# A fused transformer layer on one core: the order of loads, statistics, scatter and copy in the attention rounds

## What was changed

Only the order within a round differs; the work is the same. SyncE spreads the low halves of the queries right after the high ones, ahead of the move of the maxima, and loads H before it stores HR. VectorE makes the first norm's statistics behind the choice of experts, not ahead of the second pair of maxima; it treats the turned maxima before the residual, and the first low weights before the reciprocal of the sums. GpSimd's scatter is cut in two halves, one before and one after the second norm's root, and the first norm's root comes two selections later. ScalarE copies x2 into XR behind the third group of exponentials.

```diff
--- before.py
+++ after.py
@@ -240,22 +240,18 @@
                 for two in range(2):
                     sp.dma_start(dst[2 * slot + two:P:8, :, 0:S], src[:, two, q, :]).then_inc(s["qk_in"], 16)
 
-            def spread_keys(b):
-                keys = KA[:, b % 3]
+            def spread(b, par):
+                keys, queries = KA[:, b % 3], QA[:, par]
                 sp.wait_ge(s["hi_ok"], b + 1)
                 await_(sp, "st_ps", 8 * (b - 2))
                 spread_one(keys, 0, qkh, 1)
                 spread_one(keys, 2, qkh, 1)
                 sp.wait_ge(s["lo_ok"], b + 1)
                 spread_one(keys, 1, qkl, 1)
-
-            def spread_queries(b, par, low):
                 await_(sp, "st_ps", 8 * (b - 1))
-                if low:
-                    spread_one(QA[:, par], 2, qkl, 0)
-                else:
-                    spread_one(QA[:, par], 0, qkh, 0)
-                    spread_one(QA[:, par], 1, qkh, 0)
+                spread_one(queries, 0, qkh, 0)
+                spread_one(queries, 1, qkh, 0)
+                spread_one(queries, 2, qkl, 0)
 
             def move_maxima(b, par):
                 sp.wait_ge(s["mt_ok"], 2 * b + 2)
@@ -287,17 +283,14 @@
                     await_(sp, "h2_out", 32 * (b - 3))
                     load_rows(HR, b - 3, s["hr_in"])
                 if there(b):
-                    spread_keys(b)
-                    spread_queries(b, par, 0)
+                    spread(b, par)
                 if there(b - 1):
                     move_maxima(b - 1, 1 - par)
-                if there(b):
-                    spread_queries(b, par, 1)
-                if there(b - 3):
-                    store_h2(b - 3)
                 if there(b + 2) and there(b):
                     await_(sp, "xn_ok", b + 2)
                     load_rows(H, b + 2, s["h_in"])
+                if there(b - 3):
+                    store_h2(b - 3)
 
             rounds(sp, one)
             sp.wait_ge(s["h2_out"], 32 * NB)
@@ -372,15 +365,16 @@
                 pool.wait_ge(s["gate_step"], 2 * b + 2)
                 nc.gpsimd.tensor_tensor(XR[:, :, 1, D:D + 1], XR[:, :, 0, D:D + 1], ed[:, :, :], ALU.mult).then_inc(s["row_ok"], 1)
 
-            def scatter(b):
-                wait_apart(pool, s["row_ok"], b + 1, s["cleared"])
-                pool.wait_ge(s["x2b_ok"], b + 1)
-                pool.wait_ge(s["slot_ok"], b + 1)
-                for half, n in ((0, P), (1, TAIL)):
-                    for c in range(2):
-                        nc.gpsimd.indirect_dma_start(
-                            out=a["slots"], out_offset=bass.IndirectOffsetOnAxis(ap=slotu[0:n, half, c:c + 1], axis=0),
-                            in_=XR[0:n, half, c, :], in_offset=None).then_inc(s["scattered"], 16)
+            def scatter(b, half):
+                if half == 0:
+                    wait_apart(pool, s["row_ok"], b + 1, s["cleared"])
+                    pool.wait_ge(s["x2b_ok"], b + 1)
+                    pool.wait_ge(s["slot_ok"], b + 1)
+                n = (P, TAIL)[half]
+                for c in range(2):
+                    nc.gpsimd.indirect_dma_start(
+                        out=a["slots"], out_offset=bass.IndirectOffsetOnAxis(ap=slotu[0:n, half, c:c + 1], axis=0),
+                        in_=XR[0:n, half, c, :], in_offset=None).then_inc(s["scattered"], 16)
 
             rsqrt(mv1, rs1, nm1, nb1, "1", 0)
 
@@ -391,18 +385,22 @@
                     select(b - 2, range(2))
                 if there(b):
                     lows(b)
+                if there(b - 2):
+                    select(b - 2, range(2, 4))
                 if there(b + 1) and there(b):
                     rsqrt(mv1, rs1, nm1, nb1, "1", b + 1)
                 if there(b - 2):
-                    select(b - 2, range(2, 6))
+                    select(b - 2, range(4, 6))
                 if there(b - 4):
                     gates(b - 4)
                 if there(b - 2):
                     select_tail(b - 2)
+                if there(b - 4):
+                    scatter(b - 4, 0)
                 if there(b - 3):
                     rsqrt(mv2, rs2, nm2, nb2, "2", b - 3)
                 if there(b - 4):
-                    scatter(b - 4)
+                    scatter(b - 4, 1)
 
 
             rounds(pool, one)
@@ -522,12 +520,10 @@
                     highs(b)
                 if there(b - 2):
                     exps(b - 2, 1)
-                if there(b - 4):
-                    x2_copy(b - 4)
-                if there(b - 2):
                     exps(b - 2, 2)
                 if there(b - 4):
                     gate_exp(b - 4)
+                    x2_copy(b - 4)
                 if there(b + 1) and there(b):
                     xn_apply(b + 1)
                 if there(b - 2):
@@ -687,28 +683,26 @@
                     rotate(b)
                 if there(b - 1):
                     maxima(b - 1, 0)
-                if there(b + 1) and there(b):
-                    norm1_stats(b + 1)
-                if there(b - 1):
                     maxima(b - 1, 1)
                 if there(b - 4):
                     choose(b - 4, link2)
+                if there(b + 1) and there(b):
+                    norm1_stats(b + 1)
                 if there(b - 1):
                     maxima(b - 1, 2)
                     maxima(b - 1, 3)
                 if there(b - 4):
                     place(b - 4, link)
+                if there(b - 1):
+                    maxima_turned(b - 1, 1 - par)
                 if there(b - 3):
                     residual(b - 3, link3)
-                if there(b - 1):
-                    maxima_turned(b - 1, 1 - par)
                 if there(b + 1) and there(b):
                     x_low(b + 1, 1 - par)
-                if there(b - 2):
-                    o_sums(b - 2)
                 if there(b):
                     w_low(b, 0)
                 if there(b - 2):
+                    o_sums(b - 2)
                     o_norm(b - 2)
                 if there(b):
                     w_low(b, 1)
```

## The computation

```python
h = concat([cls, patchify(x) @ W + b, txt], axis=1)       # 16 images, 165 rows of 256, fp32
h = h + attention(layernorm(h), W_qkv, W_o)               # 16 heads of 16, rotary, causal
z = layernorm(h)
logits = z @ router_w                                     # 8 experts, top 2, softmax of the two
e_out = norm(z + gelu(z @ w1 + b1) @ w2 + b2) * gamma + beta   # per chosen expert, hidden 1024
out = h + sum over the two experts of gate * e_out
```

## Where the time went without the edit

| | before |
|---|---|
| time, median of 3 | 790.6 us |
| profiled execution, its own time | 790.88 us |
| its span | 789.2 us |
| TensorE busy (matmul) | 579.8 us, 73% |
| VectorE busy | 478.6 us, 61% |
| GpSimd busy | 430.3 us, 55% |
| ScalarE busy | 349.6 us, 44% |
| granted clock of the span | 0.843 |
| first stage, 260 to 330 us: TensorE, VectorE busy | 48.33 and 50.70 of 70 us |
| second stage, 470 to 780 us: TensorE busy | 283.34 of 310 us |

### Profiler output for the unedited kernel

How to read it: one execution, slowest core, us unless ns; L and a number is a source line. 1 busy time by engine, 2 the same in 40 slices (tenths; PEclk the granted TensorE clock), 3 DMA queues, 4 the chain that set the end, 5 groups by cost and what they waited for, 6 DMA issues and landing times. The chain is left out here.

```text
span 789.2 us, 20832 instructions
## 1 busy us (share of the span) xinstructions
PE 579.8 (73%) x7096; PEld 463.5 (59%) x7097; DVE 478.6 (61%) x1271; ACT 349.6 (44%) x734; POOL 430.3 (55%) x512
## 2 busy tenths in 40 slices
PE   6347688777677766668675103999999999999991
PEld 3234466555455544456453102999889898988771
DVE  1236777877686867687764130566666666764762
ACT  1023454455345455444442101755565456655560
POOL 5023346666777566774765501146656566566653
PEclk9757787788788788897786555999999999999996
DMA  6332433234444234443211148023323332233311
GB/s 208 100 86 67 122 110 103 74 102 116 115 121 109 69 94 115 115 119 103 56 47 45 33 126 256 5 40 55 52 44 42 52 53 42 34 42 49 43 22 20
DMA packets 77181, 63.26 MB, mean 80 GB/s; under 512 B 38967, under 2 KB 72200, under 8 KB 76712
## 3 DMA queue, kind: packets, MB, share of 16 engines
q1 hardware_dynamic: 49128, 27.22, 13.3%
q0 software_dynamic: 14224, 11.95, 10.1%
q10 hardware_dynamic: 13744, 22.95, 9.3%
HBM read 36.28 MB, written 17.54 MB: 68 GB/s over the span
## 5 line engine op out<-in xcount | busy, mean ns | idle before, releaser
L1102 PE MATMUL HP<-xh,W1H 128*128 128x256 f16 (+1 forms) x464 | 119.8, 260 | 1.6 <-DVE xl L1253 0.8
L1103 PE MATMUL HP<-xl,W1H 128*128 128x256 f16 (+1 forms) x464 | 118.8, 258 | 0.0
L1104 PE MATMUL HP<-xh,W1L 128*128 128x256 f16 (+1 forms) x464 | 118.8, 258 | 0.0
L381 POOL DMA_INDIRECT slots<-XR,slotu x64 | 94.1, 1470 | 29.1 <-issue 28.5
L1117 PE MATMUL OP<-W2H,hh 128*128 x392 | 106.8, 273 | 0.3 <-issue 0.2
L1119 PE MATMUL OP<-W2H,hl 128*128 x392 | 106.8, 273 | 0.0
L1118 PE MATMUL OP<-W2L,hh 128*128 x392 | 106.8, 273 | 0.0
L1342 POOL TENSOR_TENSOR xb<-X,b2s 128x512 f32<-128x512 f32 (+1 forms) x29 | 30.1, 1040 | 125.4 <-DVE r L1272 99.0
L1161 ACT ACTIVATE hf<-HP,b1s 128x256 f32<-128x256 f32 (+1 forms) x232 | 88.3, 431 | 22.8 <-PE HP L1104 22.8
L1264 DVE TENSOR_TENSOR hl<-hf,hh 128x512 f16<-128x512 f32 (+1 forms) x116 | 72.6, 634 | 28.6 <-ACT hh L1171 28.2
L1354 POOL DMA_INDIRECT out<-y,du x49 | 81.4, 1661 | 13.1 <-issue 11.5
(11 more groups left out here) (194 smaller groups left out, 1556.7 us busy)
## 6 DMA issues: line engine op xcount, KB each, us to landing
stg<-in_w ACTq DMA_DIRECT2D x32, 512.0 KB, 6.5
X<-slots SPq DMA_DIRECT2D x20, 258.0 KB, 2.7
KA<-qkhl SPq DMA_DIRECT2D x96, 41.2 KB
QA<-qkhl SPq DMA_DIRECT2D x96, 41.2 KB
out<-HR SPq DMA_DIRECT2D x16, 128.0 KB
W2L<-in_patch_t SPq DMA_DIRECT2D x6, 288.0 KB, 8.5
H<-in_txt SPq DMA_DIRECT2D x16, 91.0 KB
HR<-in_txt SPq DMA_DIRECT2D x16, 91.0 KB
```

Source lines behind the costliest of these rows:

```text
L381: nc.gpsimd.indirect_dma_start(out=a["slots"], out_offset=bass.IndirectOffsetOnAxis(ap=slotu[0:n, half, c:c + 1], axis=0), in_=XR[0:n, hal ...
L1102: mm(out, wh, xh[:, par, k, 0:n], start=(k == 0), stop=False)
L1103: mm(out, wh, xl[:, par, k, 0:n], start=False, stop=False)
L1104: ins = mm(out, wl, xh[:, par, k, 0:n], start=False, stop=(k == KD - 1))
```

## Expected

No engine is full; a loop of waits bounds the first-stage round of about 23.5 us. Of 2.1 us and 2 us, less new waits, it took 2.6 us times 13, 34 us off 790.6: 757 us, between 734 and 782.

## Measured

New time over old: 0.9557, so faster.

| | before | after |
|---|---|---|
| time, median | 790.89 us (4 runs) | 755.12 us (4 runs, 751.42 to 762.41) |
| ratio, 95% interval | | 0.9557 [0.9475, 0.964] |
| span of the profiled execution | 789.2 us | 760.7 us |
| granted clock of the span | 0.843 | 0.859 |
| mean round, fifth to fifteenth turning of the maxima | 23.6 us | 22.0 us |

The account below looks back on a forecast made before the run.

Parts of the forecast that it names:

- The first term: VectorE, first stage: second pair of maxima starts at 305.96 though scores were there at 303.8; 2.1 us a round, partly recoverable.
- The second: TensorE, first stage: low queries issued 2 us earlier cut its wait for QA from 3 us to about 1.
- The earlier load of H: SyncE asks for H before the store, about 2.5 us earlier; with the statistics moved, VectorE's 2.91 us wait goes.
- the other side: Later root delays x2's normalisation; last store holds HR's load and the keys: 1 us a round gives 804 us; slower, chance 0.05.
- The scatter in halves: GpSimd puts half its scatter, 3.1 us, into 2.02 us idle before the second root; rotation no longer queues; no gain priced.
- Parts of it turn into other waits: Of the 2.1 us and 2 us a round, part becomes other waits, so 2.6 us a round is taken.
- the one named: VectorE's wait for TensorE's last scores, 2.00 us, given as an example of where part of the gain would go.
- The later second root: GpSimd's later root delays x2's normalisation; counted with the late store in the 1 us a round that would give 804 us.

## Review

### Why the prediction was right, and where its steps were not

The forecast was 757 us, 34 us off 790.6; measured were 755.1 us. It was reckoned as 2.6 us in each of 13 rounds: 2.1 us by which the second pair of maxima starts behind its scores, since VectorE waits for the rows H, and 2 us of TensorE's wait for the queries QA, less what turns into other waits. The first term and its size were right. The second brought nothing, a cost of 14 to 16 us was named but left out of the sum, and a gain of 18 to 20 us had no price. That these last two nearly cancel is luck, and so is a total within 2 us.

**The main cause, the statistics out of VectorE's way.** The forecast took 2.1 us a round, 27 us in 13 rounds, for this. With the statistics moved behind the choice of experts alone, and every transfer issued in its old place, the kernel took 764.0 us against 792.7: this one move is worth 29 us (26 us by the ratio of the runs), the largest part of what was measured. It takes both the wait for H (32.4 us in 10 waits; 0.6 us left) and the statistics' own length from between the two pairs of row maxima, on which TensorE's last scores wait (32.8 us in 20 waits before). All of VectorE's moves together gave 759.0 us. The earlier load of H, the forecast's other cure for the same wait, was not needed for it.

**SyncE's order was taken for a gain and is a loss.** The forecast had the low queries 2 us and H 2.5 us earlier, and counted that as gain. Alone it is one, 773.7 us; but once the statistics no longer wait for H (0.6 us left) there is nothing for an earlier H to shorten. On top of VectorE's order it cost 14 us (773.3 against 759.0), and the change without it took 739.1 us against 755.1 with it. The forecast did name the other side, that the store, now last, holds the load of HR and behind it the keys, and its 1 us a round, 13 us, was nearly the size; but it stood beside the sum as a rival and not in it, where it belonged. With only the store put back ahead of the load of H the kernel took 743.7 us. With the store left last and ScalarE's weight loads issued some 3 us later it took 743.3 us: the store is slow when the 1 MB of weights is issued within a microsecond of it (10.6 us until the next load of HR went in the worst round, against 5.6 us where they came 2.0 us later).

**TensorE's wait for QA did not shrink.** Forecast: from 3 us to about 1. It was 21.4 us before and 20.7 us after, from 130 to 400 us. This is the step of the sum that failed. It was not the low queries that had to come sooner (they could have gone even 3 us earlier, since the high ones were issued by 290.8 us and the low ones at 293.98): putting them first cannot be told from noise (743.7 us with them first and the store in its old place, 739.1 us with all of SyncE's old order). The queries follow the keys, the keys follow the load of HR, and that waits for the store. With SyncE's old order and the rest of the change the wait is 6.5 us; with the new order three waits of 4.5 to 5.3 us, each behind a landing of 8.6 us or more, make 14.4 of the 20.7 us, in rounds of 24.4 to 25.2 us among others of 19.9 us.

**The scatter in halves was left out of the sum.** The mechanism was seen: half the scatter, 3.1 us, takes up the 2.02 us that GpSimd idles before the second root, and the next rotation need not queue behind it. But no time was set against it. The scatter in halves and the later copy were worth 20 us (759.0 to 739.1), and 18 us under SyncE's new order (773.3 to 755.1). The later copy alone gave nothing (760.2): ScalarE's wait for the scatter did fall, from 44.2 us with VectorE's order alone to 19.3 us, but GpSimd's wait for VectorE grew from 23.1 to 35.8 us. So the halves carry the gain, in the presence of the later copy; the halves alone were not run. Of the 18.9 us between the spans without and with both (755.3 and 736.4 us), 13.3 us had come by the last turning of the maxima and 5.6 us came behind it, for which the cause stays open.

**Parts of it turn into other waits**, as was said, but not into the one named. VectorE's wait for TensorE's last scores fell, from 24.7 to 15.1 us; its wait for the scores of the first two pairs of maxima grew from 5.0 to 22.3 us. The later second root does delay x2's normalisation, as was feared: ScalarE's wait for it grew from 8.4 to 48.1 us. No large cost of that shows: in the fastest kernel, 739.1 us, it is 44.9 us, and TensorE waits 5.9 us in all for that x2.

### What to carry to other kernels

When a consumer waits for a late transfer, there are two cures, an earlier transfer or a later consumer, and they do not add: price the second with the first already made. Where one engine issues transfers in a fixed order, a store followed by a reload of the same buffer makes all that stands behind it as late as its landing, so put the store where other issues cover it and away from large loads on other queues. And a change of many small moves that comes out as forecast may still hold a part that costs: here another 16 us were to be had by leaving one part out.

### What the runs showed that was not expected

In the profiles of all ten kernels GpSimd idled 4.7 to 7.2 us ahead of the 44th of the 64 indirect scatters, with nothing that the profile shows to wait for; ahead of any other it idled under 1 us, mostly 0.3 us. Of the kernel before:

```profile
373.63 1.35 POOL L381 DMA_INDIRECT slots<-XR,slotu  x1 [5.41 <-issue]
```

It comes at the same count and not at the same time (327.66 us in the fastest kernel), and where the rounds are otherwise even it makes one longer: 26.5 us instead of 20.4 with VectorE's order alone, 22.6 us instead of 19.9 in the fastest kernel. In the kernel before its round of 23.2 us is no longer than the others. That it hangs on the number of scatters issued is an inference from that; what it is, no run here shows.
